# Last attention: scores of a tile pair in four row groups and banks, output product in float32r passes

### What does this kernel compute?

```python
    ln_out = layernorm(hidden_states, ln1_s, ln1_b)
    qkv = ln_out @ w_qkv + b_qkv
    q, k, v = jnp.split(qkv, 3, axis=-1)
    ctx = merge_heads(attention(split_heads(q), split_heads(k), split_heads(v), ltor_mask))
    attn_out = ctx @ w_ao + b_ao
    x = hidden_states + attn_out
    ln_out = layernorm(x, ln2_s, ln2_b)
    q = ln_out @ w_q + b_q
    kv = encoder_states @ w_kv + b_kv
    k, v = jnp.split(kv, 2, axis=-1)
    ctx = merge_heads(attention(split_heads(q), split_heads(k), split_heads(v), cross_mask))
    cross_out = ctx @ w_co + b_co
    x = x + cross_out
    ln_out = layernorm(x, ln3_s, ln3_b)
    mlp_out = gelu(ln_out @ w1 + b1) @ w2 + b2
    return x + mlp_out
...
        q = hidden_state @ Wq + bq
        k = encoder_hidden_state @ Wk + bk
        v = encoder_hidden_state @ Wv + bv
        q = q.reshape(b, l, KVH, GROUPS, HD).transpose(0, 2, 3, 1, 4)
        k = k.reshape(b, s, KVH, HD).transpose(0, 2, 1, 3)
        v = v.reshape(b, s, KVH, HD).transpose(0, 2, 1, 3)
        scale = 1.0 / jnp.sqrt(jnp.asarray(HD, q.dtype))
        scores = jnp.einsum('bkgld,bksd->bkgls', q, k) * scale
        scores = scores + encoder_attention_mask[:, :, None, :, :]
        attn = jax.nn.softmax(scores, axis=-1)
        out = jnp.einsum('bkgls,bksd->bkgld', attn, v)
        out = out.transpose(0, 3, 1, 2, 4).reshape(b, l, H)
        out = out @ Wo + bo
        x = out + hidden_state
        mu = jnp.mean(x, axis=-1, keepdims=True)
        var = jnp.var(x, axis=-1, keepdims=True)
        return (x - mu) * jax.lax.rsqrt(var + EPS) * gamma + beta
...
x = _L0_xattn_ref(x, ctx_2048, ...)
x = _L1_xattn_ref(x, ctx_2048, ...)
return x
```

### What was edited?

The scores of a pair are made by four matmuls of 32 rows and 256 columns, one row group and one bank each, where two of 64 rows and 512 columns were; the pair then holds all four banks, and the scores of a pair wait for all row maxima of the pair before. The two units of output weights of GROUPED are split in parts during the MLP, the attention output is split by ScalarE (high part) and VectorE (low part), and the product takes three passes. The order of queries and scores ahead of the loop, and of the loop itself on TensorE and VectorE, is new. Core of the diff:

```diff
-               + [("w2", MLP, M // 2 - 1)])
+               + [("w2", MLP, M // 2 - 1), ("o", GROUPED, 0), ("o", GROUPED, 1)])
 PLAIN_UNITS = [("k", CROSS, 0), ("k", CROSS, 1), ("v", CROSS, 0), ("v", CROSS, 1), ("o", SELF, 0), ("o", SELF, 1),
                ("q", CROSS, 0), ("q", CROSS, 1), ("kv", GROUPED, 0), ("o", CROSS, 0), ("o", CROSS, 1),
-               ("q", GROUPED, 0), ("q", GROUPED, 1), ("o", GROUPED, 0), ("o", GROUPED, 1)]
+               ("q", GROUPED, 0), ("q", GROUPED, 1)]
...
-for _job in JOBS[JOB_AT["q", GROUPED, (0, 1)]:]:
+for _job in JOBS[JOB_AT["q", GROUPED, (0, 0)]:]:
     JOB_BANK[_job] = 2 + _job[2][0] % 2 if _job[0] == "q" else 7
+for _b in range(B):
+    JOB_BANK["row", GROUPED, _b] = GENERAL + _b
...
+        oT_parts = [h[:, :, :].rearrange("p h n -> p (h n)").rearrange("p (b c k) -> p b c k", b=B, c=C) for h in hT]
...
-        def scores_bank(ph, n):
-
-            if ph in MASKED:
-                return n % QUAD
-            return (4, 6)[n % 2] if n // 2 % 2 else n % 2
+        def scores_bank(n):
+            return n % QUAD
+
+        def grouped_scores(n, e):
+
+            return ps[:, (0, 1, 4, 6)[n % 2 * 2 + e // 2], e * P:(e + 1) * P]
...
-            def keep_output(ph, b, r=0):
-
-                if ph == GROUPED:
-                    act.wait_ge(attended, FIRST_TILE[ph] // 2 + b * C + r + 1)
-                    here = slice(r, r + 1)
-                else:
-                    act.wait_ge(attended, (FIRST_TILE[ph] + (b + 1) * TILES[ph] // B) // 2)
-                    here = slice(0, C)
-                if ph != SELF:
-                    last = {CROSS: SELF, GROUPED: CROSS}[ph]
-                    act.wait_ge(made["out"], count(("out", last, b)))
-                nc.scalar.copy(oT[:, b, here, :], chunks(ps[:, output_bank(ph, b), :])[:, here, :]).then_inc(o_kept, 1)
+            def keep_output(ph, b):
+
+                act.wait_ge(attended, (FIRST_TILE[ph] + (b + 1) * TILES[ph] // B) // 2)
+                if ph == CROSS:
+                    act.wait_ge(made["out"], count(("out", SELF, b)))
+                nc.scalar.copy(oT[:, b, :, :], chunks(ps[:, output_bank(ph, b), :])).then_inc(o_kept, 1)
+
+            def high_of_output(pair):
+
+                b, r = pair // C, pair % C
+                act.wait_ge(attended, FIRST_TILE[GROUPED] // 2 + pair + 1)
+                nc.scalar.copy(oT_parts[0][:, b, r, :], ps[:, output_bank(GROUPED, b), r * P:(r + 1) * P]).then_inc(
+                    o_high, 1)
...
-                    keep_output(GROUPED, (n // 2 - 1) // C, (n // 2 - 1) % C)
-            keep_output(GROUPED, B - 1, C - 1)
+                    high_of_output(n // 2 - 1)
+            high_of_output(TILES[GROUPED] // 2 - 1)
...
+            def low_of_output(pair):
+
+                b, r = pair // C, pair % C
+                dve.wait_ge(o_high, pair + 1)
+                low_of(ps[:, output_bank(GROUPED, b), r * P:(r + 1) * P], oT_parts[0][:, b, r, :],
+                       oT_parts[1][:, b, r, :], o_low)
...
+            row_max(GROUPED, 2)
             reciprocals(GROUPED, 0)
+            row_max(GROUPED, 3)
             keep_queries(GROUPED, 0, 1)
-            row_max(GROUPED, 2)
             keep_queries(GROUPED, 1, 1)
+            reciprocals(GROUPED, 1)
+            row_max(GROUPED, 4)
             keep_queries(GROUPED, 2, 1)
-            row_max(GROUPED, 3)
-            reciprocals(GROUPED, 1)
             keep_queries(GROUPED, 3, 1)
-            row_max(GROUPED, 4)
             reciprocals(GROUPED, 2)
             for n in range(TILES[GROUPED]):
                 keep_turned(dve, nc.vector.tensor_copy, GROUPED, n)
+                if n % 2 == 0 and n > 2:
+                    low_of_output(n // 2 - 2)
                 if n + LEAD - 1 < TILES[GROUPED]:
                     row_max(GROUPED, n + LEAD - 1)
                 if n + LEAD - 3 < TILES[GROUPED]:
                     reciprocals(GROUPED, n + LEAD - 3)
-                if n == TILES[GROUPED] - 3:
+                if n == TILES[GROUPED] - 2:
                     add_output(GROUPED, 0)
+            low_of_output(TILES[GROUPED] // 2 - 2)
+            low_of_output(TILES[GROUPED] // 2 - 1)
...
-            def project_output_chunk(ph, b, c):
-
+            def project_output_chunk(pair):
+
+                ph, b, c = GROUPED, pair // C, pair % C
                 if c == 0:
                     claim(("out", ph, b))
                 if c == 0 and b == B - 1:
-                    pe.wait_ge(max_done, FIRST_TILE[ph] + TILES[ph] - 2)
+                    pe.wait_ge(max_done, FIRST_TILE[ph] + TILES[ph] - 1)
                 weights = unit_there(pe, ("o", ph, c // 2))
-                pe.wait_ge(o_kept, outputs_kept(ph, b, c))
-                mm = multiply(bank(("out", ph, b)), [oT[:, b, c, :]], [w[:, (c % 2) * D:(c % 2 + 1) * D] for w in weights],
-                              c == 0, c == C - 1)
+                pe.wait_ge(o_low, pair + 1)
+                mm = multiply(bank(("out", ph, b)), [o[:, b, c, :] for o in oT_parts],
+                              [w[:, (c % 2) * D:(c % 2 + 1) * D] for w in weights], c == 0, c == C - 1)
...
-                if pair >= 2:
-                    pe.wait_ge(max_done, FIRST_TILE[ph] + 2 * (pair - 1))
-                else:
-                    pe.wait_ge(kept["q"], count(("q", ph, (C - 1 if pair else r, 0))))
+                wait(pe, max_done, FIRST_TILE[ph] + 2 * pair if pair else 0)
                 pe.wait_ge(kept["q"], count(("q", ph, (r, b))))
                 pe.wait_ge(keys_placed, 16 * 2 * QUAD)
 
-                for i in range(2):
-                    rows_of = slice(i * (P // 2), (i + 1) * (P // 2))
-                    mm = nc.tensor.matmul(ps[:, scores_bank(ph, 2 * pair + i), :], qT[rows_of, r, tokens(b)],
-                                          k_blocks[rows_of, r, b, :, :].rearrange("p e k -> p (e k)"),
+                for g in range(QUAD):
+                    rows_of = slice(g * (P // QUAD), (g + 1) * (P // QUAD))
+                    e = g % 2 * 2
+                    bank_of = (0, 1, 4, 6)[g]
+                    mm = nc.tensor.matmul(ps[:, bank_of, e * P:(e + 2) * P], qT[rows_of, r, tokens(b)],
+                                          k_blocks[rows_of, r, b, e:e + 2, :].rearrange("p e k -> p (e k)"),
                                           start=True, stop=True)
...
-                if pair:
-                    pe.wait_ge(o_kept, outputs_kept(ph, 0, pair - 1))
+                wait(pe, o_low, pair)
...
+            scores_grouped(1)
             queries(GROUPED, 0, 1)
-            scores_grouped(1)
-            for m in range(1, C):
-                queries(GROUPED, m, 1)
+            queries(GROUPED, 1, 1)
             scores_grouped(2)
+            queries(GROUPED, 2, 1)
+            queries(GROUPED, 3, 1)
             pairs = TILES[GROUPED] // 2
-            for n in range(TILES[GROUPED] - 2):
-                turn_probs(GROUPED, n)
-                if n % 2 == 0 and n + LEAD < TILES[GROUPED]:
-                    scores_grouped((n + LEAD) // 2)
-                if n % 2 and n > 2:
-                    attend_grouped(n // 2 - 1)
-                if n % 2 == 0 and n > 4:
-                    project_output_chunk(GROUPED, (n // 2 - 3) // C, (n // 2 - 3) % C)
-            turn_probs(GROUPED, TILES[GROUPED] - 2)
+            for pair in range(pairs - 1):
+                turn_probs(GROUPED, 2 * pair)
+                turn_probs(GROUPED, 2 * pair + 1)
+                if pair:
+                    attend_grouped(pair - 1)
+                if pair + LEAD // 2 < pairs:
+                    scores_grouped(pair + LEAD // 2)
+                if pair > 2:
+                    project_output_chunk(pair - 3)
+            turn_probs(GROUPED, 2 * pairs - 2)
             attend_grouped(pairs - 2)
-            project_output_chunk(GROUPED, 1, 0)
-            turn_probs(GROUPED, TILES[GROUPED] - 1)
-            project_output_chunk(GROUPED, 1, 1)
+            project_output_chunk(pairs - 4)
+            turn_probs(GROUPED, 2 * pairs - 1)
+            project_output_chunk(pairs - 3)
             attend_grouped(pairs - 1)
-            project_output_chunk(GROUPED, 1, 2)
-            project_output_chunk(GROUPED, 1, 3)
+            project_output_chunk(pairs - 2)
+            project_output_chunk(pairs - 1)
```

More of the change, by code:

```diff
@@ L181, in build @@
         kept = {kind: sem(f"{kind}_kept") for kind in ("ctx", "row", "k", "q", "v", "out")}
-        row_high, o_kept = sem("row_high"), sem("o_kept")
+        row_high, o_kept, o_high, o_low = sem("row_high"), sem("o_kept"), sem("o_high"), sem("o_low")
         kept["o"] = o_kept
@@ L296, in tile_of, with outputs_kept @@
             return n // per, n % per
-        def outputs_kept(ph, b, c=C - 1):
-            return 2 * B + b * C + c + 1 if ph == GROUPED else (0, B)[ph] + b + 1
+        def outputs_kept(ph, b):
+            return (0, B)[ph] + b + 1
         def keep_turned(eng, copy, ph, n):
@@ L373, in _ @@
```

(10 more changed lines are left out.)

### What does the profiler show before the change?

One profiled execution on the slowest core, in us unless ns is written; L12 is line 12 of the kernel. 1 busy time (PEld: TensorE's weight loads), 2 busy tenths in 40 slices (PEclk: granted clock), 3 DMA queues, 4 the chain that ended last, 5 costly groups with the idle time before them and its releaser, 6 DMA issues.

```text
span 208.0 us, 3762 instructions; the slowest of 8 cores (200.9 to 208.0 us)
## 1 busy us (share of the span) xinstructions
PE 173.7 (84%) x1240; PEld 131.3 (63%) x1240; DVE 134.7 (65%) x468; ACT 100.7 (48%) x338; POOL 55.4 (27%) x57
## 2 busy tenths in 40 slices
PE   0798989788999378598693999899999999999980
PEld 0677977664486277344462998799988676555530
DVE  2755579893947933919766462576822277998774
ACT  2248506796544351724433332564413268999500
POOL 3206002445300514213108300000000414675611
PEclk9999999999999958759999799999999999999997
DMA  6996899998000733000073069960000000000002
GB/s 148 286 355 236 246 254 336 319 327 254 0 3 0 200 157 101 0 0 0 13 280 141 13 151 320 382 229 23 0 0 0 2 3 0 6 0 0 3 2 100
DMA packets 8903, 25.43 MB, mean 122 GB/s; under 512 B 1076, under 2 KB 2868, under 8 KB 8628
## 3 DMA queue, kind: packets, MB, share of 16 engines
q1 hardware_dynamic: 8884, 25.19, 37.8%
HBM read 24.53 MB, written 0.66 MB: 121 GB/s over the span
## 4 chain that ended last, share of the span: by engine, by line
PE 45%; DVE 17%; ACT 13%; issue 12%; POOL 5%; DMA 4%; SPq 2%; POOLq 1%; DVEq 0%; ACTq 0%
PE ps L910 36%; ACT t L487 11%; DVE t L696 3%; DMA stage<-in_units 3%; DVE w_lo L266 3%; PE ps L983 2%; SPq L369 2%; PE ps L895 2%; PE ps L1014 2%; POOL k_blocks L440 2%; DVE stats L595 2%; DVE ps L677 2%; PE ps L1000 2%; POOL t L411 2%; DMA X<-in_x 1%
## 5 line engine op out<-in xcount | busy, mean ns | idle before, releaser
L487 ACT ACTIVATE t<-t,neg_max 128x128 f32<-128x128 f32 x128 | 49.6, 392 | 21.8 <-DVE neg_max L696 21.7
L411 POOL TENSOR_TENSOR t<-t,recip 128x512 f32<-128x512 f32 x32 | 33.2, 1039 | 62.2 <-DVE recip L647 62.1
L266 DVE TENSOR_TENSOR w_lo<-stage,w_hi 128x1024 fp32r<-128x1024 f32 x22 | 27.8, 1277 | 16.7 <-ACT w_hi L262 16.7
L262 ACT CAST w_hi<-stage 128x1024 fp32r<-128x1024 f32 x22 | 22.7, 1046 | 17.7 <-DMA stage<-in_units 10.3
L910 PE MATMUL ps<-xT_hi,w_lo 128*128 128x256 f32 x96 | 28.2, 293 | 2.3 <-DVE xT_lo L636 1.4
L910 PE MATMUL ps<-w_plain,oT 128*128 128x512 f32 x48 | 26.2, 678 | 2.3 <-ACT oT L502 2.3
L910 PE MATMUL ps<-xT_lo,w_hi 128*128 128x256 f32 x96 | 27.7, 289 | 0.0
L910 PE MATMUL ps<-xT_hi,w_hi 128*128 128x256 f32 x96 | 27.6, 288 | 0.0
L404 POOL TENSOR_TENSOR X<-X,rows 128x512 f32<-128x512 f32 x8 | 11.1, 1399 | 59.4 <-PE ps L895 46.4
L487 ACT ACTIVATION_READ_ACCUMULATOR t<-t,neg_max 128x1 f32 x128 | 24.3, 190 | 0.0
L1014 PEld LDWEIGHTS ps<-ident,t 128*128 128x128 f32 x128 | 14.2, 141 | 11.9 <-POOL t L411 6.0
(11 more groups left out here) (83 smaller groups left out, 281.2 us busy)
## 6 DMA issues: line engine op xcount, KB each, us to landing
stage<-in_units SPq DMA_DIRECT2D x22, 512.0 KB, 7.2
w_plain<-in_units SPq DMA_DIRECT2D x11, 512.0 KB, 7.2
k_blocks<-in_units SPq DMA_DIRECT2D x4, 512.0 KB, 12.0
rows<-in_rows SPq DMA_DIRECT2D x1, 1280.0 KB, 16.7
rows<-in_rows SPq DMA_DIRECT2D x1, 1088.0 KB, 15.9
X<-in_x SPq DMA_DIRECT2D x2, 256.0 KB, 3.0
t<-in_ctx SPq DMA_DIRECT2D x2, 256.0 KB, 4.6
rows<-in_rows SPq DMA_DIRECT2D x1, 512.0 KB, 11.2
```

The lines of the kernel that those rows point to most:

```text
L262: nc.scalar.copy(w_hi[:, n % RING, :], stage[:, n % STAGES, :]).then_inc(unit_high, 1)
L266: nc.vector.tensor_tensor(w_lo[:, n % RING, :], stage[:, n % STAGES, :], w_hi[:, n % RING, :].bitcast(F32), ALU.subtract).then_inc(unit_lo ...
L411: nc.gpsimd.tensor_tensor(tn, tn, recip[:, at % T_RING, :].unsqueeze(2).to_broadcast([P, QUAD, P]), ALU.mult).then_inc(probs_done, 1)
L487: ins = nc.scalar.activation(tn, tn, ACT.Exp, bias=neg_max[:, at % T_RING, i:i + 1], scale=-1.0, accum_out=sums[:, at % T_RING, i:i + 1])
```

### How long did it take before?

| | us |
|---|---|
| time, median of 3 runs (lowest, highest) | 211.23 (210.47, 213.37) |
| the profiled execution: its time, and its span on the slowest core | 209.79, 208.0 |
| spans of the 8 cores | 200.9 to 208.0 |
| TensorE, VectorE, ScalarE, GpSimd busy in the span | 173.7, 134.7, 100.7, 55.4 |

### Did it help?

Slower: a run takes 2.1% more time than it did.

| | before | after |
|---|---|---|
| time, median (lowest, highest), 4 runs each | 210.96 us (210.47, 213.37) | 215.57 us (213.50, 217.66) |
| spans of the 8 cores in the profiled execution | 200.9 to 208.0 us | 206.5 to 211.7 us |
| stretch S on one core: second addition of the MLP sum to the last normalisation | 42.4 us | 47.7 us |

The ratio after to before is 1.0209, with a 95% interval of 1.0146 to 1.0272: 3.1 to 5.7 us slower. The loss is clear of the scatter, but whether it is above 2% is not settled.

A forecast was written before the change was run, and what follows sets the result against it. In the last attention it took ScalarE as hardly idle, VectorE without slack and TensorE only just behind. Terms -1.0 - 0.4 + 1.2 + 1.3 gave about +1, so 211.9 us, range 208.5 to 215.3.

The forecast's parts named there:

- ScalarE's unbroken stretch starts sooner: Last attention, ahead of the steady loop: issuing the third scores sooner starts ScalarE's unbroken exponentials about 1 us earlier.
- stalls in the loop: Scores wait for all row maxima of the pair before: 0.1 to 0.2 us per pair, 1 to 1.5 us over the loop.
- tail: Tail of the last attention: the shorter output product gives 0.4 us.
- end: Between last copy and first statistics: the last low part, waiting for attention output and high part, adds 1.3 us.
- The low part's own time: VectorE in the last attention: one 128x128 subtraction per pair, estimated 0.25 us, using up its slack against 3.24 us.
- Where it stands: Low part on VectorE: the last one stands before the first statistics, after attention output and high part, adding 1.3 us.
- TensorE's shorter work: Scores halve to 0.55 us, three passes take 0.65 us: frees 1.05 us per pair, 8 us in all, mostly off path.
- The way to slower that was named: Scores and product before the next turning: rounds of 4.0 us instead of 3.24 for six pairs, ending near 216 us.
- No cost in the MLP: MLP: the extra splitting lies in idle time of both engines, so it adds nothing.

### Why was the prediction wrong?

The forecast was 211.9 us, no change; the kernel took 215.57 us against 210.96, slower by 2.1% (1.5 to 2.7%). The stretch from the end of the MLP to the last normalisation grew from 42.4 to 47.7 us, which is as much as the whole loss. The main cause is the low part of the attention output, a subtraction of 0.28 us per pair on VectorE. With it left out and all three passes kept, the stretch took 43.3 us: 4.3 of the 5.2 us lost hang on it. Of these, 0.8 us lie in the loop, 2.1 us in the run-out behind the last exponentials, and 1.4 us at the very end. One path through the runs adds up to the loss: the new order without its loop +0.5, the new loop of TensorE +1.4, four-group scores -0.3, three passes instead of plain float32 -0.65, low part +4.3, together +5.2 us. The shares depend on the path: the four-group scores gained 0.3 us beside the plain product and 1.4 us beside the split one.

The forecast's sum had four terms. The traces give each of them in the stretch, as the difference to the kernel before in microseconds:

| term of the sum | forecast | changed kernel | low part left out |
|---|---|---|---|
| ScalarE's unbroken stretch starts sooner (start of the exponentials of the sixth of 16 tiles) | -1.0 | -0.87 | -0.87 |
| stalls in the loop (from there to the last tile's exponentials) | +1.2 | +1.93 | +1.12 |
| tail (from there to the last attention output) | -0.4 | +2.78 | +0.65 |
| end (from there to the last normalisation) | +1.3 | +1.38 | 0.00 |
| sum | +1.1 | +5.22 | +0.90 |

The step that failed is the tail: a shorter product was to gain 0.4 us there, and 2.8 us were lost, 2.1 us of them to the low part, for which each attention output waits. The loop term was 0.7 us short; 0.8 us of it go with the low part.

- **The low part's own time: right.** It was put at 0.25 us of VectorE; it took 0.28 us, and followed its neighbours at 0.2 us.
- **Where it stands: half seen, and this is the step that failed.** The forecast gave the low part one wait, at the very end, between the last copy and the first statistics, at 1.3 us. That was right: with the last low part moved behind the statistics the stretch fell by 1.24 us. But every attention output also waits for the low part of the pair before, and VectorE's program has that subtraction behind the copy of a turned tile. TensorE stood 5.3 us in seven such waits. In the loop much of this was hidden, since without the low part the last tile's exponentials come only 0.8 us sooner. Behind them nothing hides it: turning, copy, low part, attention output, product, next turning follow in series. From the last tile's exponentials to the last attention output the kernel took 8.8 us; it was 6.1 us before, and 6.7 us without the low part. The forecast had a gain of 0.4 us there. With the turning of the last tile merely put ahead of the attention output of the last pair but one, 1.3 us came back.
- **Third scores sooner, so ScalarE starts 1 us earlier: right in size, the reason only in part.** The third pair's scores started 8.4 instead of 11.0 us behind the end of the MLP, and the exponentials of the sixth tile 0.87 us sooner than before. But with the scores in two matmuls and two sets of banks, in the same new order, the third scores started at 9.2 us and the sixth tile's exponentials 0.3 us later than before. That tile's row maxima stand behind the first turned copy on VectorE, which started at 12.3 us in the changed kernel, 13.2 us before and 13.5 us with the two sets. The fourth pair's scores started later (13.9 instead of 12.7 us): in the changed kernel TensorE waited 1.2 us for row maxima of the third pair, the last of which stand behind that copy. The four banks alone are not the cause, since with the two sets of banks the fourth scores started at 13.8 us as well.
- **Loop stalls of 1 to 1.5 us: too small, at 1.9 us.** With the low part left out they were 1.1 us. The round is as foreseen: row maxima, 0.65 us of scores beside one copy, row maxima, with 0.17 us of idle VectorE. What was missed beside the low part is the order of TensorE, of which the forecast priced the extra matmuls alone. With both the split product and the four-group scores undone the new loop still took 1.4 us more than the old, 0.5 us of them up to the last exponentials and 0.9 us behind: its scores stand behind a turning that waits for GpSimd and behind an attention output.
- **TensorE's shorter work: right in sign, too large, and mostly off the path, as said.** Scores fell from 1.06 to 0.65 us per pair (forecast: halved). Three passes took 0.81 us, with the first 0.34 us apart from the second and the others 0.23 us. The forecast had 0.65 us, from a mean spacing of 0.20 us in the MLP. That mean was misread, as it mixes matmuls of 256 columns, 0.12 us apart, with those of 512, which are 0.23 us apart there too; only the latter are like the product. Rows of the kernel before:

```profile
156.36 0.28 PE L910 MATMUL ps<-xT_hi,w_hi 128*128 128x256 f32 x1
156.48 0.39 PE L910 MATMUL ps<-w_hi,hT_lo 128*128 128x512 f32 x1
156.71 0.40 PE L910 MATMUL ps<-w_lo,hT_hi 128*128 128x512 f32 x1
```

With the plain product in the changed kernel a chunk (the product for one pair) takes 0.96 us, so it gains 0.15 us and not the 0.48 us that was claimed. TensorE's busy time in the stretch fell by 4 us, and the time rose. In the run-out the product does stand in the series: three passes with no low part were 0.65 us faster in all than the plain product.
- **The way to slower that was named** ended near 216 us, close to the time measured, but by rounds of 4.0 us for six pairs. From one pair's scores to the next the rounds took 3.28, 3.47, 3.48 and 3.86 us; the rest came from the end of the kernel. The time agreed and the mechanism did not.
- **No cost in the MLP: not contradicted.** The difference of the stretch alone, 5.2 us, lies inside the interval of the whole loss, 3.1 to 5.7 us.

Why these waits cannot simply be dropped: all pairs' outputs go to one bank. The Trainium skill, "PSUM — Partial Sum Buffer", section "PSUM bank collisions raise a hardware error", asks for a semaphore by bank and quadrant, not by address, between a TensorE write and another engine's read. By that rule a second reader of the bank lengthens the time for which the next output must wait; the seven waits of TensorE that this reader ended took 0.44 to 1.07 us each, part of it for the copy ahead of the subtraction. No run here shows a collision.

The Trainium skill, "TensorEngine Tiling (Array Packing)", section "Gotcha 1: PSUM Pressure", says that different row tiles write to different banks. In this kernel the four row groups take all four banks, and the trace shows a wait for them: 1.2 us of TensorE ahead of the fourth scores, ended by row maxima of the pair before. Yet the runs with two sets of banks were slower in this order, at 49.0 against 47.7 us with the split product and 44.3 against 44.0 us with the plain one.

Left open: whether a better place for the low part (ahead of the copy of the turned tile, or on another engine), or the old loop joined to the four-group scores or to the split product, would bring the kernel below its time before. None of these was tried, so what the new loop costs beside the changed parts is not shown; the 1.4 us are from the kernel with both undone.

### What carries over to other kernels?

Splitting an operand adds an operation between a product and its next use; price it as a link in the chain that it joins, once for every operation that waits for it, with whatever stands ahead of it in that engine's program, and not as busy time. Follow the last two or three rounds of a pipelined loop instruction by instruction, since waits that the loop hides come out in full where it drains. And when several parts change at once, cost the order of the instructions as a part of its own: here it took 1.9 us with both of the others undone.

### What did the runs show of the hardware?

- Scores in float32: two matmuls of 64 rows and 512 columns took 1.06 us to the next instruction, four of 32 rows and 256 columns 0.65 us, so half the columns in twice the row groups gave 0.61 of the time and not half.
- A 128x128 by 512 product took 0.86 to 0.96 us in plain float32 and 0.81 us in three float32r passes, of which the first took 0.34 us and the others 0.23 us each. Where the operands are already split the passes pay a little; a split has to be paid from 0.05 to 0.15 us.
- The last attention's stretch agreed within 0.1 us over all eight cores of the profile before and of that after, while whole runs of the same kernel lay 3 us apart (210.47 to 213.37 us before). A stretch read core by core settled differences of 0.3 us that the totals could not show.
